# The dense rows of the first attention phase without a transposed copy; the second attention phase turns them itself

## The edit

`Hidden` in phase n = 0 no longer transposes and no longer stores the transposed copy (the same class in the layer before still does, since `turns` is set for n = 0 of its own counter). `Last` loads the plain rows, transposes them on TensorE into a bank of PSUM, has ScalarE copy them to SBUF, and multiplies one step later. That bank is `pX`, which until now was the second bank of `Next` in phase n = 1; the bank that `hpT` leaves in phase n = 0 becomes a second bank of `Next` there. `lead` moves into a buffer that is free by then.

```diff
-        K["turned"] = [... for n, kb in enumerate(KBS)]
+        K["turned"] = [... for n, kb in enumerate(KBS[0:2])]
 class Hidden:
-        self.hT, self.sd = sb("hhT", [D, RG, 2, GROUP]), sb("hsd", [P, RG, PER * self.w])
-        self.pP, self.pT = pP, ps("hpT", [D, 2, 2 * P])
+        self.sd, self.pP = sb("hsd", [P, RG, PER * self.w]), pP
+        self.turns = n == 0
+        if self.turns:
+            self.hT, self.pT = sb("hhT", [D, RG, 2, GROUP]), ps("hpT", [D, 2, 2 * P])
...
     def elu(self, v, i, b, half, banks):
...
-        v.wait_ge(self.s_turn, half_upto(i, b, half, RG))
+        if self.turns:
+            v.wait_ge(self.s_turn, half_upto(i, b, half, RG))
...
     def transfers(self, sp, first, count, at):
-                (lambda i, b: self.store_h(sp, i, b), at + 4, 2, first, count, 0),
-                (lambda i, b: self.store_hT(sp, i, b), at + 5, 2, first, count, 0)]
+                (lambda i, b: self.store_h(sp, i, b), at + 4, 2, first, count, 0)]
     def tensor(...):   # the turns are gone from the second list
     def scalar(...):   # the takes are gone from the second list
 class Last:
-        self.x, self.x3 = sb("lx", [D, RG, 2 * GROUP]), sb("lx3", [P, RG, PER, D])
+        self.x, self.x3 = sb("lx", [P, RG, PER, HC]), sb("lx3", [P, RG, PER, D])
+        self.xT, self.pT = sb("lxT", [D, 2, 2, 2 * P]), pT
     def load(self, sp, i, b):
-        sp.wait_ge(self.s_mm, half_upto(i, b, 1, RG))
-        sp.dma_start(self.x[:, b], self.K["turned"][2][RG * i + b]).then_inc(self.s_ld[b], 16)
+        sp.wait_ge(self.s_turn, half_upto(i, b, 1, RG))
+        sp.dma_start(flat(self.x[:, b]), self.hg[RG * i + b]).then_inc(self.s_ld[b], 16)
+    def turn(self, pe, i, b, half):
+        pe.wait_ge(self.s_ld[b], 16 * i + 16)
+        pe.wait_ge(self.s_xT, half_upto(i, b, half) - 1)
+        for kb in range(2):
+            for j in range(2):
+                at = (2 * kb + j) * P
+                last = pe.transpose(self.pT[:, at:at + P], self.x[:, b, 2 * half + j, kb * D:(kb + 1) * D], self.K["ident"][:, :])
+        last.then_inc(self.s_turn, 1)
+    def take(self, act, i, b, half):
+        act.wait_ge(self.s_turn, half_upto(i, b, half))
+        act.wait_ge(self.s_mm, half_upto(i, b, half, 1))
+        act.copy(self.xT[:, half].rearrange("d k r -> d (k r)"), self.pT[:, :]).then_inc(self.s_xT, 1)
     def product(self, pe, i, b, half):
-        pe.wait_ge(self.s_ld[b], 16 * i + 16)
+        pe.wait_ge(self.s_xT, half_upto(i, b, half))
...
-                last = pe.matmul(to, self.x[:, b, at:at + P], self.K["g3d"][:, kb, :], start=False, stop=(kb == 1),
+                last = pe.matmul(to, self.xT[:, half, kb, j * P:(j + 1) * P], self.K["g3d"][:, kb, :], start=False, stop=(kb == 1),
     def tensor(self, pe, first, count, at, banks):
-        product at + half
+        product at + 1 + half, then turn at + half
     def scalar(self, act, step, first, count, at, banks):
-        exp at + half; roots at + 3; rows at + 7
+        exp at + 1 + half, then take at + half; roots at + 4; rows at + 8
     def vector, transfers: every place but the load's is one step later
 def gat:
-            N = Next(nc, K, n + 1, sb, ps, sem, banks[0:2] if n == 0 else (ps("npT", [D, 512]), ps("npN", [P, 512]), pX))
+            N = Next(nc, K, n + 1, sb, ps, sem, (*banks[0:2], ps("npN1", [P, 512])) if n == 0 else (ps("npT", [D, 512]), ps("npN", [P, 512])))
-        lead = sb("lead", [P, O])
+        lead = flat(bc)[:, 0:O]
```

More of the change, by code:

```diff
@@ L107, in build @@
         K["sd"] = [dram(f"sd{n}", (NR, 2 * h)) for n, h in enumerate(HEADS)]
-        K["turned"] = [dram(f"turned{n}", (GROUPS, D, kb * GROUP)) for n, kb in enumerate(KBS)]
+        K["turned"] = [dram(f"turned{n}", (GROUPS, D, kb * GROUP)) for n, kb in enumerate(KBS[0:2])]
         K["home_pre"] = [dram(f"home_pre{n}", (U + 1, P, 2 * w)) for n, w in enumerate(WIDE)]
@@ L1507, in landed @@
         for b in range(RG):
-            for s in (self.s_hst[b], self.s_hTst[b], self.s_sdst[b]):
+            for s in (self.s_hst[b], self.s_sdst[b], *((self.s_hTst[b],) if self.turns else ())):
                 sp.wait_ge(s, 16 * (units(b) + 1))
@@ L1555, in transfers @@
         return [(lambda i, b: self.load(sp, i, b), at, 2, first, count, 0),
-                (lambda i, b: self.store_h(sp, i, b), at + 4, 2, first, count, 0),
-                (lambda i, b: self.store_hT(sp, i, b), at + 5, 2, first, count, 0)]
+                (lambda i, b: self.store_h(sp, i, b), at + 4, 2, first, count, 0)]
     def tensor(self, pe, first, count, at, banks):
         return [[(lambda i, b, half=half: self.product(pe, i, b, half, banks), at + half, 2, first, count, 0) for half in range(2)],
-                [(lambda i, b, half=half: self.turn(pe, i, b, half), at + 1 + half, 2, first, count, 0) for half in range(2)]]
+                []]
     def scalar(self, act, step, first, count, at, banks):
         return [[(lambda i, b, half=half: self.exp(act, i, b, half, banks), at + half, 2, first, count, 0) for half in range(2)],
-                [(lambda i, b, half=half: self.take(act, i, b, half), at + 1 + half, 2, first, count, 0) for half in range(2)]]
+                []]
     def vector(self, v, step, first, count, at, banks):
@@ L1858, with __init__ @@
 class Last:
-    def __init__(self, nc, K, out, sb, ps, sem):
+    def __init__(self, nc, K, out, sb, ps, sem, pT):
         self.K, self.w = K, 2 * H3
-        self.x, self.x3 = sb("lx", [D, RG, 2 * GROUP]), sb("lx3", [P, RG, PER, D])
+        self.x, self.x3 = sb("lx", [P, RG, PER, HC]), sb("lx3", [P, RG, PER, D])
+        self.xT, self.pT = sb("lxT", [D, 2, 2, 2 * P]), pT
         self.e, self.h, self.u, self.y = (sb("l" + c, [P, n, GROUP]) for c, n in (("e", 2), ("h", 2), ("u", RG), ("y", RG)))
@@ L1871, in __init__ @@
             sem("l" + m) for m in ("mm", "e", "h", "u", "mv", "rs", "shift", "y", "gate"))
+        self.s_turn, self.s_xT = sem("lturn"), sem("lxT")
+        self.hg = grouped(K["rows"][2])
         self.xg, self.og, self.sdg = grouped(K["rows"][0]), grouped(out), grouped(K["sd"][2])
@@ L1903, in product @@
             for kb in range(2):
-                at = kb * GROUP + (2 * half + j) * P
-                last = pe.matmul(to, self.x[:, b, at:at + P], self.K["g3d"][:, kb, :], start=False, stop=(kb == 1),
+                last = pe.matmul(to, self.xT[:, half, kb, j * P:(j + 1) * P], self.K["g3d"][:, kb, :], start=False, stop=(kb == 1),
                                  skip_group_check=True)
@@ L1955, in transfers @@
         return [(lambda i, b: self.load(sp, i, b), at, 2, first, count, 0),
-                (lambda i, b: self.store_sd(sp, i, b), at + 4, 2, first, count, 0),
-                (lambda i, b: self.store(sp, i, b), at + 10, 2, first, count, 0)]
+                (lambda i, b: self.store_sd(sp, i, b), at + 5, 2, first, count, 0),
+                (lambda i, b: self.store(sp, i, b), at + 11, 2, first, count, 0)]
     def tensor(self, pe, first, count, at, banks):
-        return [[(lambda i, b, half=half: self.product(pe, i, b, half), at + half, 2, first, count, 0) for half in range(2)], []]
+        return [[*((lambda i, b, half=half: self.product(pe, i, b, half), at + 1 + half, 2, first, count, 0) for half in range(2)),
+                 *((lambda i, b, half=half: self.turn(pe, i, b, half), at + half, 2, first, count, 0) for half in range(2))], []]
@@ L1962, in scalar @@
     def scalar(self, act, step, first, count, at, banks):
-        return [[(lambda i, b, half=half: self.exp(act, i, b, half), at + half, 2, first, count, 0) for half in range(2)],
-                [(lambda i, b: self.roots(act, step, i, b), at + 3, 2, first, count, 0.5),
-                 (lambda i, b: self.rows(act, i, b), at + 7, 2, first, count, 0)]]
+        return [[*((lambda i, b, half=half: self.exp(act, i, b, half), at + 1 + half, 2, first, count, 0) for half in range(2)),
+                 *((lambda i, b, half=half: self.take(act, i, b, half), at + half, 2, first, count, 0) for half in range(2))],
+                [(lambda i, b: self.roots(act, step, i, b), at + 4, 2, first, count, 0.5),
+                 (lambda i, b: self.rows(act, i, b), at + 8, 2, first, count, 0)]]
@@ L1967, in vector @@
     def vector(self, v, step, first, count, at, banks):
-        return [*((lambda i, b, half=half: self.elu(v, i, b, half), at + half, 2, first, count, 0) for half in range(2)),
-                (lambda i, b: self.total(v, step, i, b), at + 2, 2, first, count, 1),
-                (lambda i, b: self.shifts(v, i, b), at + 4, 2, first, count, 0)]
+        return [*((lambda i, b, half=half: self.elu(v, i, b, half), at + 1 + half, 2, first, count, 0) for half in range(2)),
+                (lambda i, b: self.total(v, step, i, b), at + 3, 2, first, count, 1),
+                (lambda i, b: self.shifts(v, i, b), at + 5, 2, first, count, 0)]
@@ L1972, in prime_pe @@
     def prime_pe(self, pe):
         pe.sem_inc(self.s_mm, 2 * RG)
```

(6 more changed lines are left out.)

## The program it belongs to

```python
def _gat(x, src, dst, W, a_src, a_dst, b, concat):
    h = (x @ W).reshape(n, h_, c_)
    e = (h * a_src).sum(-1)[src] + (h * a_dst).sum(-1)[dst]
    e = jnp.where(e > 0, e, 0.2 * e)
    m = jax.ops.segment_max(e, dst, num_segments=n)
    w = jnp.exp(e - m[dst])
    denom = jax.ops.segment_sum(w, dst, num_segments=n)
    alpha = w / (denom[dst] + 1e-16)
    out = jax.ops.segment_sum(h[src] * alpha[:, :, None], dst, num_segments=n)
    out = out.reshape(n, h_ * c_) if concat else out.mean(axis=1)
    return out + b
# every node has a loop to itself; 4 heads of 64, 4 heads of 64, 6 heads of 128
h = jax.nn.elu(_gat(x, src, dst, W1, as1, ad1, b1, True) + x @ s1W + s1b)
h = jax.nn.elu(_gat(h, src, dst, W2, as2, ad2, b2, True) + h @ s2W + s2b)
h = jax.nn.elu(_gat(h, src, dst, W3, as3, ad3, b3, False) + h @ s3W + s3b)
```

## The kernel as it stood

| What | Value |
| --- | --- |
| Time, median of 3 runs (lowest to highest) | 6268.81 us (6266.82 to 6270.44) |
| The profiled execution's own time | 6273.94 us |
| Its span in the profile | 6272.1 us |
| Mean granted TensorE clock | 0.813 |
| TensorE products busy | 4199.7 us, 67% |
| VectorE busy | 3988.8 us, 64% |
| GpSimd busy | 3922.6 us, 63% |
| ScalarE busy | 3484.7 us, 56% |
| Memory read, written | 581.00 MB, 669.13 MB, 199 GB/s over the span |
| Stores of `turned` from `hhT` in phase n = 0 | 98 of 512.0 KB, 5.6 us to landing |
| Loads of `lx` from `turned` in phase n = 1 | 98 of 512.0 KB, 5.2 us to landing |

### One profiled run, no edit

The page is one execution under the profiler, slowest core; times in us unless marked ns, Lnnn a source line. Parts: engine busy times, 40 slices in busy tenths (PEclk is TensorE's granted clock), DMA queues, the critical chain, the costliest instruction groups (busy, mean ns, idle before and its releaser), DMA issues. The chain is left out here.

```text
span 6272.1 us, 88302 instructions
## 1 busy us (share of the span) xinstructions
PE 4199.7 (67%) x20807; PEld 3080.5 (49%) x20840; DVE 3988.8 (64%) x13563; ACT 3484.7 (56%) x8858; POOL 3922.6 (63%) x4450
## 2 busy tenths in 40 slices
PE   1333339997436666799979699976488860088885
PEld 0111124554225555677758588855477750044443
DVE  4444446666758888666643566654678760387776
ACT  0111114445868888788856355546466650088887
POOL 2777767773566666355547466657266657577776
PEclk8555559998557777899989899987699985599998
DMA  5222227644867777699979699976499970144443
GB/s 211 63 63 63 63 67 124 129 132 146 286 200 207 223 222 222 225 332 337 338 261 323 212 357 359 353 234 195 144 317 330 322 249 5 21 135 132 132 132 96
DMA packets 796519, 1248.42 MB, mean 199 GB/s; under 512 B 257432, under 2 KB 401572, under 8 KB 794344
## 3 DMA queue, kind: packets, MB, share of 16 engines
q1 hardware_dynamic: 669832, 1027.99, 49.5%
q0 software_dynamic: 126176, 214.79, 13.4%
HBM read 581.00 MB, written 669.13 MB: 199 GB/s over the span
## 5 line engine op out<-in xcount | busy, mean ns | idle before, releaser
L442 POOL DMA_INDIRECT g_got<-rows,srcb x588 | 575.0, 978 | 558.2 <-DVE g_diff L2135 410.4
L442 POOL DMA_INDIRECT g_seen<-sd,srcb x588 | 566.5, 963 | 248.6 <-issue 191.1
L442 POOL DMA_INDIRECT g_got<-rows,hidx x588 | 589.3, 1002 | 179.2 <-issue 178.9
L2306 PE MATMUL g_pY<-g3w,g_dT 128*128 128x512 f32 (+1 forms) x1568 | 558.8, 512 | 1.2 <-ACT g_heads L2365 1.1
L442 POOL DMA_INDIRECT l_got<-x,edge_idx x393 | 372.7, 948 | 208.6 <-DVE l_bu L1368 103.1
L442 POOL DMA_INDIRECT e_xs<-in_x,e_slot x392 | 384.0, 980 | 119.3 <-issue 119.3
L610 PE MATMUL e_psT<-ident,e_acc 128*128 128x128 f32 x196 | 93.3, 476 | 521.9 <-DVE e_acc L563 521.9
L637 ACT ACTIVATE e_attv<-e_logit,batt 128x1 f32<-128x1 f32 x196 | 57.7, 294 | 672.8 <-DVE e_logit L550 672.8
L2306 PEld LDWEIGHTS g_pY<-g3w,g_dT 128*128 128x128 f32 x1568 | 306.4, 201 | 228.5 <-issue 212.3
L1520 PE MATMUL g_bank<-g2d,g_hx 128*128 128x264 f32 x1568 | 406.3, 389 | 0.0
L2365 ACT ACTIVATE g_heads<-g_pY,g_s 128x128 f32<-128x128 f32 x1176 | 320.2, 392 | 109.8 <-PE g_pY L2306 109.5
(11 more groups left out here) (516 smaller groups left out, 14631.1 us busy)
## 6 DMA issues: line engine op xcount, KB each, us to landing
g_pre<-home_pre SPq DMA_DIRECT2D x198, 264.0 KB
rows<-g_h SPq DMA_DIRECT2D x198, 256.0 KB
rows<-l_hh SPq DMA_DIRECT2D x98, 512.0 KB, 5.1
turned<-l_hhT SPq DMA_DIRECT2D x98, 512.0 KB, 5.1
g_hx<-turned SPq DMA_DIRECT2D x98, 512.0 KB, 6.2
rows<-g_hh SPq DMA_DIRECT2D x98, 512.0 KB, 5.7
turned<-g_hhT SPq DMA_DIRECT2D x98, 512.0 KB, 5.6
accd<-g_acc SPq DMA_DIRECT2D x196, 256.0 KB, 3.3
```

What stands on the lines that cost most here:

```text
L442: return pool.indirect_dma_start(dst, None, table, bass.IndirectOffsetOnAxis(idx, 0))
L2306: last = pe.matmul(to, dT[:, k % 2, kb, t * P:(t + 1) * P], rhs, start=(kb == 0), stop=(kb == KB - 1))
```

## Measured

Slower: a run takes 1.5% more time than it did.

The changed kernel takes 6364.66 us (median of 4 runs, 6357.47 to 6371.7) where the one before takes 6269.62 us beside it. The ratio is 1.0153, with a 95% interval of 1.014 to 1.0165: the change makes the kernel about 95 us slower. The prediction was 6233 us.

A forecast was written before the change was run, and what follows sets the result against it. TensorE was taken to bound both stages of phase n = 0, the DMA engines just behind; neither engine was full in phase n = 1's lone stage. 6268.8 - 23 - 41 + 20 + 8 = 6233 us, between 6200 and 6278.

The forecast's parts named there:

- TensorE bounds phase n = 0; alone, GpSimd's gathers then end last: 23 us: Phase n = 0, lone stage: transposes leaving 52 groups give 47 us, but GpSimd then ends last, so 23 us gained.
- Woven, 46 groups at 0.9 us: 41 us, as the store allows more: Phase n = 0, woven stage: 0.9 us less TensorE work a group gains 41 us; the dropped store would allow more.
- In phase n = 1, alone, neither engine is full, so the copies' 61 us are absorbed in part: 20 us lost: Phase n = 1, lone stage: ScalarE and TensorE have room, so the copies' 61 us cost only 20 us.
- the way that I named as strongest to slower: Phase n = 1 absorbs nothing: copies cost 61 us alone, transposes and lost bank 41 us woven; 6307 us. Slower: chance 0.15.
- Woven, 0.9 us of transposes fits, and the lost bank adds a little: 8 us lost: Phase n = 1, woven stage: 0.9 us in about 12 fits TensorE's idle time; with the single bank, 8 us lost.
- Phase n = 0's part alone, 64 us: Phase n = 0, lone and woven stages together: 23 and 41 us gained, 64 us in all.

## Looking back

### Why the prediction was wrong

The change took transposes, copies and a second store out of the first attention phase (n = 0) and put transposes and copies into the dense pass of the second (n = 1). The kernel became 95 us slower (6364.66 against 6269.62 us, ratio 1.0153), where 36 us faster was forecast.

**The main cause** is that ScalarE's copies close a ring with TensorE in the stage in which the second phase's dense groups run alone. A product waits for the copy of its turned rows, that copy stands in ScalarE's program behind the exponential of the product before, and that exponential waits for that product. So the two engines take turns, 2.5 us a half group at full clock and 4.0 us at half, and in 200 us of that stage ScalarE took 49 exponentials where it took 71 before. The stretch from the first load to the first edge product grew from 359.4 to 489.8 us. Four numbers show it. Without the copies but with every transpose the stretch was 356.0 us and the kernel took 6247.24 us (ratio 0.9952). With the copies but no transpose it was 491.5 us and the kernel took 6377.93 us (1.0161). With the same work, but the transposes ahead of the product and the copy ahead of the exponential, it was 421.8 us and the kernel took 6319.62 us (1.0079). With the transposes alone moved ahead, which leaves the copy behind the exponential, it was 509.4 us and the kernel took 6397.92 us (1.0198). Nor is it the clock by itself: in the last of these the granted clock of the stage was 0.77, above the 0.73 of the kernel before.

So the copies bring the loss, and their place behind the exponential brings 68 us of the 130.4. The other 62.4 us are left with the order turned round. They are close to the copies' own 61 us, and whether they are that time or what is left of the ring, no run separates.

Point by point:

- *TensorE bounds phase n = 0; alone, GpSimd's gathers then end last: 23 us.* Right. From its first load to the first step of the softmax behind the gathers that stage went from 271.0 to 249.6 us, 21.4 us less, and VectorE now sat 27.2 us idle for the last gathers.
- *Woven, 46 groups at 0.9 us: 41 us, as the store allows more.* Too large. From the first to the last edge product this stage went from 571.0 to 540.5 us, 30.5 us less (23 to 28 less in the six other runs). TensorE is still busy for 295.66 of 300 us there, and the DMA share is still 1.00, at 335 GB/s instead of 357. I had counted the DMA engines as having room; that window shows none. That they took the missing 10 us wasn't isolated. Over the whole phase 54.9 us came out (47 to 54 in the others) where 64 were forecast.
- *In phase n = 1, alone, neither engine is full, so the copies' 61 us are absorbed in part: 20 us lost.* **This is the step that failed.** The stretch lost 130.4 us, over twice the copies' own time. I read the busy shares (ScalarE 175.64 and TensorE 181.00 of 272 us) as idle time that could be filled. But a copy that a product waits for isn't filling; its place in the program decides what else the product now waits for. Even the way that I named as strongest to slower, 6307 us with the 61 us paid in full, was 58 us too low, for the same reason: it priced the copy, not the exponential, the roots and the rows that stand ahead of it. Only with the copy moved ahead of the exponential was the stretch longer by about that price, 62.4 us.
- *Woven, 0.9 us of transposes fits, and the lost bank adds a little: 8 us lost.* The stage lost 30.3 us. The bank shows no part in it: without transposes and copies the stage took 597.7 us with one bank and 596.8 with two. With the transposes alone it took 619.1 us, with the copies alone 616.6, and with both 625.2, so either brings most of it. Which wait carries it stays open.
- *Phase n = 0's part alone, 64 us.* The direction holds, the size was somewhat less: with nothing turned in phase n = 1 the kernel took 6213.6 us, ratio 0.9907, 51 us less than the kernel before beside it. The second bank that the next product gained there wasn't tested by itself.

The clock made the ring dearer. TensorE's granted clock in the lone stage fell from 0.73 to 0.62 as it waited for each copy, and in the run with copies and no transposes to 0.50, which is 1.2 GHz throughout. The Trainium skill, page "TensorE: Matmul & The Clock Gate", section "HAM oscillation — how this bites in real kernels", describes waits between blocks of products that send the clock back to its lower level each time; that run agrees in that the clock is low where TensorE waits again and again, here for a copy in place of a transfer. It differs in that the level stayed at 0.50 throughout, with waits of 1.07 us in most steps, and did not go up and down.

The ring is longest where ScalarE also loads its tables for the square roots: two loads of 1283 ns in every fourth half-group step, which then takes 5.6 us. The Trainium skill, page "ScalarE: Activation LUTs", section "What ACT_TABLE_LOAD costs", gives about 1283 ns for the load, which the trace agrees with, and about 1380 ns of drain with it. The trace shows no such stretch: a load that starts at 4300.81 us is followed by its function at 4302.10, and it starts right behind a copy that ends at 4300.78, so the measurement decides, and 1.3 us is what I count.

### What to carry to other kernels

When a new step goes between a load and a product, write down for each engine what stands ahead of it in that engine's program, and follow the waits round until they meet: if product, consumer and feeder come back to the same product, the ring's length sets the price, and it can be twice the new step's duration. Busy shares under 70% on both engines of such a ring are no reserve; they are what a ring looks like. Where work on TensorE was feared to be the cost, the run without the copies shows the opposite for the lone stage: transposes in its gaps were free (356.0 us against 359.4) and raised its clock. In the woven stage, where TensorE had little idle time, they cost 21 us (619.1 against 597.7).

### What was not expected of the hardware

Added TensorE work could leave a stage as long as it was, by way of the clock: with 52 x 8 transposes more in the lone stage and no copies, the granted clock of that stage was 0.91 (0.73 before, 0.72 in the run with neither transposes nor copies), TensorE's busy time only about the same (186.53 us of 265 against 181.00 of 272), and the stretch 356.0 us against 359.4. The reverse also held: taking the transposes out of the changed kernel lowered the clock from 0.62 to 0.50 and left the stretch as long (491.5 against 489.8 us).
